# Moving the mix, norm and weight-split steps of a MetaFormer block between and along the engine queues

## The chip, the cores and the metric

The kernel runs on one core of a Trainium2 chip. The metric is the device time of one execution in microseconds (us). The engines have queues of their own that run in order and meet only by semaphores: TensorE (PE, matrix products and transposes), VectorE (DVE), ScalarE (ACT), GpSimd (POOL, which also issues the indirect DMAs) and SyncE (SP, which issues the other DMAs). "PEld" in a profile is the loading of weights into PE.

## The reference

The input x is (8, 512, 16, 16), which is 2048 tokens of 512 channels in 8 batches. It is layer-normed over the channels and multiplied by a gate per batch and channel, which comes from mean, maximum and standard deviation of each channel against their median, and this is added to x. Then each token is layer-normed and goes through one shared gated MLP and through one of 8 experts, chosen by a router (top 1):

```
x = x + conv_gate(ln_c(x))                      # gate: sigmoid(sum_k cfc * (stat - median)**3) per (batch, channel)
t = tokens(x);  n = ln_t(t)
logits = n @ router_w.T;  top, idx = top_k(logits, 1);  w = sigmoid(top)
routed = w * (silu(n @ w1[idx]) * (n @ v1[idx])) @ w2[idx]
shared = (silu(n @ sg.T) * (n @ su.T)) @ sd.T
out = t + routed + shared
```

All matrices are 512x512 and all data are float32.

## The kernel before

The 2048 tokens are 16 tiles of 128 (t = 0 to 15), tile t belongs to batch t // 2. Float32 products are made of a high and a low part of each operand (HI, LO; low = value - high), three matmuls for each product of parts. A weight set has three matrices, GATE, UP and DOWN; set 0 is the shared MLP, sets 1 to 8 are the experts. `w_parts` holds two sets at a time, `w_raw` is where the weights arrive by DMA.

The first 60 us compute the statistics, their median and the gates. The part that matters here follows.

Each tile goes through these steps, each on one engine:
- `norm_a(t)`, called `again(t)` for t >= 4 (ACT, L640): the channel-normed tile, written to one of four buffers `tiles[:, t % 4, :]`.
- mix: this times the gate, and x plus the product. For tiles 0 to 3 (`SINGLE` = 4) by DVE (L967, L969), for 4 to 15 by POOL's `mix_tile` (L494, L496), which raises `pool_mixed`.
- `measure(t)` (DVE, L979, L982): mean and variance of the mixed tile. For t >= 4 it waits for `pool_mixed`. It raises `stats_b`.
- `rstd_tile(t)` (POOL, L486, L488): two tiny instructions, eps and the power -0.5. It waits for `stats_b`.
- `norm(t)` (DVE, `norm_tile`: L996 for tiles 0 to 3, L993 for the others): the normed tile, back into `tiles`. It raises `xn_ready`; SP stores the tile to `xn_d`.
- `prepare(t)` (PE, L1429): four transposes into the PSUM bank `tx`. Then `turn_hi(t)` (ACT, L645) and `turn_lo(t)` (DVE, L1000) make the high and low part of the transposed tile, of which `xlo` counts the tiles.

The shared MLP works in two ways. Tiles 0 to 3 go one by one: gate product, up product, `silu_gate` (ACT, L652), `gated` (DVE, L1024), `transpose_h` (PE, L1436), `h_hi` (ACT, L662), `h_lo` (DVE, L1018), down product (PE, into bank `yb`), `add_shared` (DVE, L1029), which adds the result to x and raises `y_used`. Tiles 4 to 15 go in three quads of four tiles, with the chunks of hidden rows m = 4 to 15: `chunk_gate(m)`, `chunk_up(m)` (PE, L1507), `silu_gate`, `gated`, `chunk_hi` (ACT, L657), `chunk_lo` (DVE, L1013), and `quad_down` (PE, L1532). `chunk_gate(4)` waits until `xlo` has counted eight tiles. `spread_gate(b)` (PE, L1422) turns a gate into a PSUM bank, `store_gate` (ACT, L674) copies it out.

When the logits of all tiles are there, `choose` and `slots_of_tokens` (DVE, L1170 to L1195) find the expert and the slot of each token, with `rank` on PE between them; `place` and `fields` (DVE, L1199 to L1217) build the matrices for `fill_slots` (PE, L1650), and `slot_tables` (DVE, L1225 to L1234) the index tables that POOL's gathers wait for. Meanwhile PE works on the chunks 12 to 15. `block_experts` (DVE, L1246 to L1253) follows chunk 15.

The weights of the first expert (set 1, `at` = 0) are split by ACT (`split_hi`, L572, raises `whi`) and by DVE (`lo_of(k, 0)`, L1039, raises `wlo`). SP loads the next set into `w_raw` when `wlo` says that it is free. Behind `quad_down(3)` a loop runs over the blocks of routed tokens; nothing of it is changed.

The order of all this is written out by hand, once for each engine, in lists of calls.

Of the kernel before, what the change touches and what calls it, by code (L numbers as in the profile page):

```python
# [45 lines left out]
def program(nc, B, x_tok, conv_par, router, weights, xn_d, z_d, out):  # L46
# [12 lines left out]
    with ExitStack() as ctx:  # L59
# [341 lines left out]
        def _(pool):  # L401
# [88 lines left out]
            def mix_tile(t, u, batch):  # L490

                pool.wait_ge(a_again, t + 1)
                pool.wait_ge(gates_stored, batch - STORED_GATES.start + 1)
                pool.tensor_tensor(tiles[:, u, :], tiles[:, u, :], gate_rows(batch), ALU.mult).then_inc(pool_gated, 1)  # L494
                pool.wait_ge(pool_gated, t - SINGLE + 1)
                pool.tensor_tensor(x_sb[:, t, :], x_sb[:, t, :], tiles[:, u, :], ALU.add).then_inc(pool_mixed, 1)  # L496

            for t in range(NT):
                if SINGLE <= t + 1 < NT:
                    mix_tile(t + 1, (t + 1) % RING, (t + 1) // 2)  # L500
                rstd_tile(t, t % RING)

            pool.wait_ge(w_ready, 1)
            own(pool.tensor_tensor(route_w[:, :], powers[:, 3, 0:NT], route_w[:, :], ALU.pow))
            own(pool.tensor_scalar(route_w[:, :], route_w[:, :], 1.0, None, ALU.add))
            pool.tensor_tensor(route_w[:, :], route_w[:, :], powers[:, 2, 0:NT], ALU.pow).then_inc(w_ready, 1)

            def rows(table, b):
                return bass.IndirectOffsetOnAxis(ap=table[:, b:b + 1], axis=0)
# [60 lines left out]
        def _(act):  # L570
# [125 lines left out]
            def turn_hi(t):  # L696
                x_hi(t, x_parts(t, HI))

            def again(t):
                norm_a(t, t % RING)  # L700
# [5 lines left out]
            turn_hi(2)  # L706
            keep_logits(1)

            again(5)
            h_hi(0, 0)  # L710
            silu_gate(1, 1)
            turn_hi(3)
            again(6)
            keep_logits(2)
            keep_logits(3)

            h_hi(1, 1)
            silu_gate(2, 0)
            again(7)
            turn_hi(4)  # L720
            again(8)
            turn_hi(5)
            store_gate(6, mb)

            h_hi(2, 0)
            silu_gate(3, 1)
            again(9)
            turn_hi(6)
            turn_hi(7)
            store_gate(7, mb)  # L730

            h_hi(3, 1)
# [67 lines left out]
        def _(dve):  # L800
# [188 lines left out]
            def norm_tile(t, u):  # L989

                dve.wait_ge(rstd_b, t + 1)
                if t >= SINGLE:
                    dve.scalar_tensor_tensor(out=tiles[:, u, :], in0=x_sb[:, t, :], scalar=x1_mv[:, u, 0:1],  # L993
                                             in1=x1_rstd[:, u:u + 1].to_broadcast([P, C]), op0=ALU.subtract, op1=ALU.mult).then_inc(xn_ready, 1)
                    return
                dve.tensor_scalar(tiles[:, u, :], tile_of(x_sb, t), x1_mv[:, u, 0:1], x1_rstd[:, u:u + 1], ALU.subtract, ALU.mult).then_inc(xn_ready, 1)  # L996

            def x_lo(n, hi, lo):
# [53 lines left out]
            def norm(t):  # L1052
                norm_tile(t, t % RING)

            def measure(t):
                measure_tile(t, t % RING)
# [9 lines left out]
            norm(3)  # L1066
            h_lo(0, 0)
            gated(1, 1)
            norm(4)
            turn_lo(3)  # L1070
            measure(5)
            add_shared(0)
            norm(5)

            h_lo(1, 1)
            measure(6)
            gated(2, 0)
            turn_lo(4)
            norm(6)
            add_shared(1)  # L1080
            turn_lo(5)
            measure(7)

            h_lo(2, 0)
            norm(7)
            gated(3, 1)
            turn_lo(6)
            measure(8)
            turn_lo(7)
            add_shared(2)  # L1090

            h_lo(3, 1)
            take_logits(0)
# [204 lines left out]
            gated(14, 0)  # L1298
            chunk_lo(14)
            slot_tables()  # L1300
            lo_of(GATE, 0)
            lo_of(UP, 0)
            gated(15, 1)
            chunk_lo(15)
            block_experts()
# [40 lines left out]
        def _(pe):  # L1346
# [245 lines left out]
            transpose_h(2, 0)  # L1592
            up_product(3, 3, 1, 0, 0)
            prepare(6)
            down_product(2, 0, 0, 0, lambda: prepare(7))
            spread_gate(7)

            chunk_gate(4)
# [136 lines left out]
```

## Time and profile before

| | us |
|---|---|
| median of 3 runs (409.9 to 410.01) | 409.93 |
| the profiled execution | 409.93 |
| its span, first to last instruction | 408.0 |
| PE busy | 381.1 (93%) |
| DVE busy | 246.8 (60%) |
| POOL busy | 171.1 (42%) |
| ACT busy | 162.3 (40%) |

PE's share is an average over the start, where it is often idle, and the rest, where it is hardly ever. Times in the rows are from the start of the span. In a timeline an instruction's start and duration are given, and in brackets how long its engine had been idle and what ended that.

### The profile page before, as it was taken

To read this page: it belongs to the slowest core of one execution; us is meant where nothing else is said; L and a number is where in the kernel's file an instruction comes from. 1 tells how busy PE (TensorE), PEld (TensorE's weight loads), DVE (VectorE), ACT (ScalarE), POOL (GpSimd) and SP (SyncE) were. 2 spreads that over 40 slices of the span, in tenths; PEclk is the share of its full clock that TensorE was granted. 3 is DMA by queue.
4 is the path that set the end of the run, shared out by engine and by line. 5 is a ranking of instruction groups with operands and counts; after the bars stand their busy time and mean duration, and the time that the engine had idled before them with its cause. 6 is when DMAs were issued, how large, how long until landed. Compare 5 with 4: busy or idle time off the path is not lost.

```text
span 408.0 us, 6524 instructions
## 1 busy us (share of the span) xinstructions
PE 381.1 (93%) x1862; PEld 297.8 (73%) x1866; DVE 246.8 (60%) x443; ACT 162.3 (40%) x267; POOL 171.1 (42%) x210
## 2 busy tenths in 40 slices
PE   5875779999999999999898999999999999999994
PEld 2542247887778778778777888888888888888883
DVE  6997866856456525364789557556375654676222
ACT  4996853333423222321122643154264415354110
POOL 6787813665156420050060444426435442445201
PEclk9998889999999999999999999999999999999999
DMA  7900502112111611020054958726656773752200
GB/s 294 417 14 0 206 0 80 51 53 77 53 51 53 206 52 53 0 78 26 0 213 174 355 195 292 243 80 255 211 161 217 293 253 100 265 183 77 86 33 31
DMA packets 14763, 55.95 MB, mean 137 GB/s; under 512 B 2575, under 2 KB 2575, under 8 KB 11280
## 3 DMA queue, kind: packets, MB, share of 16 engines
q1 hardware_dynamic: 9936, 40.93, 27.9%
q0 software_dynamic: 4800, 14.69, 9.8%
q8 instruction: 14, 0.23, 0.2%
q14 instruction: 13, 0.11, 0.1%
HBM read 43.02 MB, written 13.63 MB: 139 GB/s over the span
## 4 chain that ended last, share of the span: by engine, by line
PE 79%; DVE 9%; ACT 6%; issue 3%; POOL 2%; DMA 1%; DVEq 0%; POOLq 0%; ACTq 0%
PE GU L1444 32%; PE yb L1444 15%; PE GU L1507 14%; PE tx L1429 4%; PE yb L1532 4%; PE th L1532 3%; PE th L1436 3%; ACT tiles L584 2%; DVE search_junk L914 2%; PE mb L1486 1%; ACT scratch L595 1%; ACT scratch L599 1%; DVE w_parts L1039 1%; DMA x_sb<-x_tok 1%; PE mb L1444 1%
## 5 line engine op out<-in xcount | busy, mean ns | idle before, releaser
L1444 PE MATMUL GU<-w_parts,xT 128*128 (+1 forms) x576 | 141.8, 395 | 0.0
L1444 PEld LDWEIGHTS GU<-w_parts,xT 128*128 128x128 f32 x576 | 105.9, 188 | 21.2
L522 POOL DMA_INDIRECT out<-x_sb,scatidx x20 | 37.2, 1860 | 95.5 <-DVE x_sb L1282 93.4
L1507 PE MATMUL GU<-w_parts 128*128 128x512 f32 x288 | 69.0, 394 | 0.0
L1444 PE MATMUL yb<-w_parts,hT 128*128 (+1 forms) x276 | 67.3, 391 | 0.0
L1507 PEld LDWEIGHTS GU<-w_parts 128*128 128x128 f32 x288 | 53.3, 188 | 11.3
L1039 DVE TENSOR_TENSOR w_parts<-w_raw,w_parts 128x2048 f32 (+1 forms) x24 | 54.9, 2289 | 7.0 <-issue 6.4
L1024 DVE TENSOR_TENSOR hidden<-hidden,GU 128x512 f32<-128x512 f32 x36 | 24.7, 687 | 56.9 <-PE GU L1507 28.3
L1444 PEld LDWEIGHTS yb<-w_parts,hT 128*128 128x128 f32 x276 | 51.4, 188 | 10.5
L662 ACT ACTIVATE hT<-th 128x512 fp32r<-128x512 f32 x24 | 14.3, 598 | 112.0 <-PE th L1436 112.0
L572 ACT ACTIVATE w_parts<-w_raw 128x2048 f32 (+1 forms) x24 | 45.2, 1910 | 4.1 <-issue 3.8
L513 POOL DMA_INDIRECT tiles<-xn_d,tokidx x20 | 21.8, 1092 | 30.4 <-DVE slotinfo L1234 24.6
L1018 DVE TENSOR_TENSOR hT<-th,hT 128x512 fp32r<-128x512 f32 x24 | 16.5, 689 | 27.4 <-ACT hT L662 27.4
L652 ACT ACTIVATE hidden<-GU 128x512 f32<-128x512 f32 x36 | 21.7, 602 | 27.6 <-PE GU L1507 26.8
L1352 PE MATMUL th<-ones_bf 128*128 128x512 bf16 x89 | 27.7, 450 | 5.0 <-POOL hidden L432 4.8
L1282 DVE SCALAR_TENSOR_TENSOR x_sb<-yb,slotinfo,x_sb 128x512 f32<-128x512 f32 x19 | 14.2, 749 | 25.9 <-PE yb L1444 25.9
L517 POOL DMA_INDIRECT x_sb<-z_d,tokidx x20 | 20.7, 1034 | 19.3 <-DMA z_d<-x_sb 13.5
L1429 PE MATMUL tx<-ident,tiles 128*128 128x128 f32 x140 | 21.0, 272 | 0.1
L645 ACT ACTIVATE w_parts<-tx 128x512 fp32r<-128x512 f32 x12 | 7.2, 599 | 32.7 <-PE tx L1429 32.7
L645 ACT ACTIVATE xT<-tx 128x512 fp32r<-128x512 f32 x23 | 13.7, 595 | 16.2 <-PE tx L1429 16.2
L1352 PEld LDWEIGHTS th<-ones_bf 128*128 128x128 bf16 x92 | 9.5, 110 | 13.7 <-POOL hidden L432 4.5
L1429 PEld LDWEIGHTS tx<-ident,tiles 128*128 128x128 f32 x140 | 16.7, 140 | 2.6 <-issue 0.5
(257 smaller groups left out, 475.0 us busy)
## 6 DMA issues: line engine op xcount, KB each, us to landing
w_raw<-weights SPq DMA_DIRECT2D x27, 1024.0 KB, 5.4
x_sb<-x_tok SPq DMA_DIRECT2D x8, 512.0 KB, 7.7
xn_d<-tiles SPq DMA_DIRECT2D x16, 256.0 KB, 2.0
z_d<-x_sb SPq DMA_DIRECT2D x16, 256.0 KB, 2.1
tiles<-xn_d,tokidx POOLq DMA_INDIRECT x20, 5.1
x_sb<-z_d,tokidx POOLq DMA_INDIRECT x20, 5.7
out<-x_sb,scatidx POOLq DMA_INDIRECT x20, 6.9
conv<-conv_par SPq DMA_DIRECT2D x1, 10.0 KB, 9.7
```

The costliest lines, as they stand in the source:

```text
L513: pool.indirect_dma_start(xg[:, b % RING, :], None, xn_d[:, :], rows(tokidx, b)).then_inc(xg_in[b % RING], 16)
L522: pool.indirect_dma_start(out[:, :], rows(scatidx, b), zg[:, b % RING, :], None, bounds_check=T - 1, oob_is_err=False).then_inc(o_out[b % ...
L572: act.activation(hi, raw, ACT.Copy).then_inc(whi, 1)
L645: act.activation(to, tx[:, :].rearrange("p (k t) -> p k t", k=KC), ACT.Copy).then_inc(xhi, 1)
L652: act.activation(hidden[:, parity, :], gu(parity, GATE), ACT.Silu).then_inc(silu, 1)
L1024: dve.tensor_tensor(hidden[:, parity, :], hidden[:, parity, :], gu(parity, UP), ALU.mult).then_inc(hid_ready, 1)
L1039: dve.tensor_tensor(lo, w_raw[:, k, :, :], hi.bitcast(F32), ALU.subtract).then_inc(wlo, 1)
L1352: pe.matmul(bank[:, :], ones_bf[:, :], ones_bf[:, 0:1].to_broadcast([P, C]), start=True, stop=True)
L1429: last = pe.transpose(tx[:, k * P:(k + 1) * P], src[:, k * P:(k + 1) * P], ident[:, :])
L1444: last = pe.matmul(dst, left[:, lp, kc, :], wset(q, k, wp, kc), start=(i == 0), stop=(i == 3 * KC - 1))
L1507: last = pe.matmul(dst, wset(0, which, wp, kc)[:, rows], x[:, xp, kc, :], start=(i == 0), stop=(i == 3 * KC - 1))
L1532: last = pe.matmul(bank[:, :], quad_h(i, hp)[:, t % QUAD * P:(t % QUAD + 1) * P], wset(0, DOWN, wp, i), start=(i == 0 and hp == HI and wp ...
```

## The change

- POOL: `mix_tile(t)` is called directly ahead of `rstd_tile(t)`; before, `mix_tile(t + 1)` was called ahead of `rstd_tile(t)`.
- POOL: the low parts of the GATE and UP matrices of set 1 are computed there, in eight pieces of 128x512, behind the routing weights; the two calls `lo_of(GATE, 0)` and `lo_of(UP, 0)` on DVE are gone.
- DVE: `norm_tile` uses the tensor_scalar form for all tiles.
- ACT: `again(5)` to `again(9)` stand later in the list; DVE: the calls for tiles 3 to 8 are in another order; PE: `prepare(7)` stands behind `down_product(2)` and no longer in its middle.

```diff
@@ POOL
             for t in range(NT):
-                if SINGLE <= t + 1 < NT:
-                    mix_tile(t + 1, (t + 1) % RING, (t + 1) // 2)
+                if t >= SINGLE:
+                    mix_tile(t, t % RING, t // 2)
                 rstd_tile(t, t % RING)
...
+            for k in (GATE, UP):
+                pool.wait_ge(whi, k + 1)
+                for kc in range(KC):
+                    low = pool.tensor_tensor(w_parts[:, 1, k, LO, kc, :], w_raw[:, k, kc, :],
+                                             w_parts[:, 1, k, HI, kc, :].bitcast(F32), ALU.subtract)
+                low.then_inc(wlo, 1)
@@ ACT
-            again(5)
             h_hi(0, 0)
             silu_gate(1, 1)
             turn_hi(3)
-            again(6)
+            again(5)
             keep_logits(2)
             keep_logits(3)
 
             h_hi(1, 1)
             silu_gate(2, 0)
+            again(6)
+            turn_hi(4)
+            turn_hi(5)
             again(7)
-            turn_hi(4)
-            again(8)
-            turn_hi(5)
             store_gate(6, mb)
 
             h_hi(2, 0)
             silu_gate(3, 1)
-            again(9)
+            again(8)
             turn_hi(6)
             turn_hi(7)
+            again(9)
             store_gate(7, mb)
@@ DVE, norm_tile
                 dve.wait_ge(rstd_b, t + 1)
-                if t >= SINGLE:
-                    dve.scalar_tensor_tensor(out=tiles[:, u, :], in0=x_sb[:, t, :], scalar=x1_mv[:, u, 0:1],
-                                             in1=x1_rstd[:, u:u + 1].to_broadcast([P, C]), op0=ALU.subtract, op1=ALU.mult).then_inc(xn_ready, 1)
-                    return
                 dve.tensor_scalar(tiles[:, u, :], tile_of(x_sb, t), x1_mv[:, u, 0:1], x1_rstd[:, u:u + 1], ALU.subtract, ALU.mult).then_inc(xn_ready, 1)
@@ DVE
             norm(3)
             h_lo(0, 0)
             gated(1, 1)
+            turn_lo(3)
             norm(4)
-            turn_lo(3)
+            add_shared(0)
+
             measure(5)
-            add_shared(0)
+            h_lo(1, 1)
             norm(5)
-
-            h_lo(1, 1)
-            measure(6)
             gated(2, 0)
             turn_lo(4)
+            measure(6)
+            add_shared(1)
             norm(6)
-            add_shared(1)
             turn_lo(5)
+
+            h_lo(2, 0)
             measure(7)
-
-            h_lo(2, 0)
-            norm(7)
             gated(3, 1)
             turn_lo(6)
+            norm(7)
+            add_shared(2)
             measure(8)
             turn_lo(7)
-            add_shared(2)
...
             slot_tables()
-            lo_of(GATE, 0)
-            lo_of(UP, 0)
             gated(15, 1)
@@ PE
             prepare(6)
-            down_product(2, 0, 0, 0, lambda: prepare(7))
+            down_product(2, 0, 0, 0)
+            prepare(7)
             spread_gate(7)
```

The first place is POOL's queue at tiles 3 and 4 (L486 and L488 are an rstd, L494 and L496 a mix). Before:

```order
L486 TENSOR_TENSOR x1_rstd<-x1_mv,eps 128x1 [waits stats_b]
L488 TENSOR_TENSOR x1_rstd<-x1_rstd,powers 128x1 [waits x1_eps]
L494 TENSOR_TENSOR tiles<-tiles,w_raw 128x512 [waits gates_stored,a_again]
L496 TENSOR_TENSOR x_sb<-x_sb,tiles 128x512 [waits pool_gated]
L486 TENSOR_TENSOR x1_rstd<-x1_mv,eps 128x1 [waits stats_b]
L488 TENSOR_TENSOR x1_rstd<-x1_rstd,powers 128x1 [waits x1_eps]
L494 TENSOR_TENSOR tiles<-tiles,w_raw 128x512 [waits gates_stored,a_again]
L496 TENSOR_TENSOR x_sb<-x_sb,tiles 128x512 [waits pool_gated]
```

These are rstd(2), mix(4), rstd(3), mix(5). POOL at the same place after the change, from rstd(2) on:

```order
L486 TENSOR_TENSOR x1_rstd<-x1_mv,eps 128x1 [waits stats_b]
L488 TENSOR_TENSOR x1_rstd<-x1_rstd,powers 128x1 [waits x1_eps]
L486 TENSOR_TENSOR x1_rstd<-x1_mv,eps 128x1 [waits stats_b]
L488 TENSOR_TENSOR x1_rstd<-x1_rstd,powers 128x1 [waits x1_eps]
L494 TENSOR_TENSOR tiles<-tiles,w_raw 128x512 [waits gates_stored,a_again]
L496 TENSOR_TENSOR x_sb<-x_sb,tiles 128x512 [waits pool_gated]
L486 TENSOR_TENSOR x1_rstd<-x1_mv,eps 128x1 [waits stats_b]
L488 TENSOR_TENSOR x1_rstd<-x1_rstd,powers 128x1 [waits x1_eps]
```

rstd(2), rstd(3), mix(4), rstd(4): the mix of tile 4 now stands behind the rstd of tile 3.

The second place is DVE's queue around down_product(2), between the gated product of tile 3 and the h_lo of tile 3. Before (L1024 gated, L1000 turn_lo, L979 and L982 measure, L1029 add_shared, L1018 h_lo):

```order
L1024 TENSOR_TENSOR hidden<-hidden,GU 128x512
L1000 TENSOR_TENSOR w_parts<-tx,w_parts 128x4x128
L979 BN_STATS bn_parts<-x_sb 128x6
L982 BN_AGGR x_mv<-bn_parts 128x2
L1000 TENSOR_TENSOR w_parts<-tx,w_parts 128x4x128
L1029 TENSOR_TENSOR x_sb<-x_sb,yb 128x512
L1018 TENSOR_TENSOR hT<-th,hT 128x512
```

DVE after the change, the same stretch, with norm(7) (L999) and with add_shared(2) (L1032) in it:

```order
L1027 TENSOR_TENSOR hidden<-hidden,GU 128x512
L1003 TENSOR_TENSOR w_parts<-tx,w_parts 128x4x128
L999 TENSOR_SCALAR tiles<-x_sb,x_mv,x_rstd 128x512
L1032 TENSOR_TENSOR x_sb<-x_sb,yb 128x512
L986 BN_STATS bn_parts<-x_sb 128x6
L989 BN_AGGR x_mv<-bn_parts 128x2
L1003 TENSOR_TENSOR w_parts<-tx,w_parts 128x4x128
L1021 TENSOR_TENSOR hT<-th,hT 128x512
```

add_shared(2), which reads the result of the down product, moved from behind turn_lo(7) to ahead of measure(8).

The third place is POOL's queue between the routing weights and the gathers. Before:

```order
L504 TENSOR_TENSOR route_w<-powers,route_w 128x16
L505 TENSOR_SCALAR route_w<-route_w 128x16
L506 TENSOR_TENSOR route_w<-route_w,powers 128x16
L513 DMA tiles<-xn_d,tokidx 128x512 x4
L517 DMA x_sb<-z_d,tokidx 128x512 x3
```

And POOL at that place after the change:

```order
L504 TENSOR_TENSOR route_w<-powers,route_w 128x16
L505 TENSOR_SCALAR route_w<-route_w 128x16
L506 TENSOR_TENSOR route_w<-route_w,powers 128x16
L511 TENSOR_TENSOR w_parts<-w_raw,w_parts 128x512 x8
L520 DMA tiles<-xn_d,tokidx 128x512 x4
L524 DMA x_sb<-z_d,tokidx 128x512 x3
```

Eight subtractions came in ahead of the gathers; on DVE the two instructions of L1039 between slot_tables and the gated product of chunk 15 are gone.

## Rows read from the trace of the kernel before

**Rows 1.** Windows: stretch: its length, busy us and instructions per engine, clock, DMA.
```profile
core 0: us, PE busy (x) PEld busy (x) DVE busy (x) ACT busy (x) POOL busy (x), PEclk, DMA share, GB/s
64.00:200.00 136.00, 135.68 (x678) 107.87 (x676) 74.45 (x139) 41.02 (x67) 49.50 (x55) 1.00 0.17 61
200.00:202.00 2.00, 0.60 (x8) 0.35 (x7) 2.00 (x5) 0.00 (x0) 0.00 (x0) 1.00 0.00 0
213.00:216.00 3.00, 1.56 (x7) 0.99 (x6) 2.83 (x15) 0.00 (x0) 0.05 (x1) 1.00 0.98 401
36.00:38.00 2.00, 0.00 (x0) 0.00 (x0) 1.03 (x2) 2.00 (x6) 2.00 (x2) 0.92 0.00 0
38.00:44.00 6.00, 5.60 (x16) 1.41 (x17) 5.15 (x19) 4.96 (x11) 6.00 (x6) 0.50 0.36 130
```

**Rows 2.** The chain that ended last: start us, us, engine, what it writes.
```profile
77.28 0.44 PE tx L1429 x4
...
98.03 1.39 PE yb L1444 x6
...
99.53 0.63 PE tx L1429 x4
...
101.98 2.77 PE GU L1507 x12
...
215.22 3.02 PE yb L1532 x12
```

**Rows 3.** Timeline of POOL, the mix of tile 5: start us, us, instruction.
```profile
75.39 1.29 POOL L494 TENSOR_TENSOR tiles<-tiles,w_raw 128x512 f32<-128x512 f32 x1
76.76 1.35 POOL L496 TENSOR_TENSOR x_sb<-x_sb,tiles 128x512 f32<-128x512 f32 x1
```

**Rows 4.** Timeline of DVE: norm(2), measure(4) and norm(3).
```profile
67.78 0.55 DVE L996 TENSOR_SCALAR tiles<-x_sb,x_mv,x_rstd 128x512 f32<-128x512 f32 x1 [0.35 <-POOL x_rstd L488]
...
74.45 0.70 DVE L979 BATCH_NORM_STATS2 bn_parts<-x_sb 128x6 f32<-128x512 f32 x1
...
75.46 1.50 DVE L996 TENSOR_SCALAR tiles<-x_sb,x_mv,x_rstd 128x512 f32<-128x512 f32 x1
```

**Rows 5.** Timelines of ACT and DVE: the high and low part of tile 7.
```profile
100.19 0.60 ACT L645 ACTIVATE w_parts<-tx 128x512 fp32r<-128x512 f32 x1 [1.53 <-PE tx L1429]
...
100.83 0.69 DVE L1000 TENSOR_TENSOR w_parts<-tx,w_parts 128x512 fp32r<-128x512 f32 x1 [0.56 <-ACT w_parts L645]
```

**Rows 6.** Timelines of POOL and DVE where both work on SBUF.
```profile
49.75 2.49 POOL L479 TENSOR_TENSOR w_parts<-w_raw,w_parts 128x512 fp32r<-128x512 f32 x2 [0.58 <-ACT w_parts L614]
...
90.09 1.28 POOL L494 TENSOR_TENSOR tiles<-tiles,w_raw 128x512 f32<-128x512 f32 x1
...
90.16 1.76 DVE L993 SCALAR_TENSOR_TENSOR tiles<-x_sb,x_mv,x_rstd 128x512 f32<-128x512 f32 x1 [0.81 <-POOL x_rstd L488]
```

**Rows 7.** Timelines of POOL and DVE from the choice of the expert on.
```profile
174.53 2.91 POOL L504 TENSOR_TENSOR route_w<-powers,route_w 128x16 f32<-128x16 f32 x1 [17.94 <-DVE route_w L1172]
...
177.89 2.93 POOL L506 TENSOR_TENSOR route_w<-route_w,powers 128x16 f32<-128x16 f32 x1
...
174.68 0.29 DVE L1175 TENSOR_TENSOR tiles<-tiles,rev 128x128 f32<-128x128 f32 x1
...
181.78 0.17 DVE L1185 TENSOR_SCALAR stats_rows<-stats_rows 128x8 f32<-128x8 f32 x1
...
189.47 0.69 DVE L1024 TENSOR_TENSOR hidden<-hidden,GU 128x512 f32<-128x512 f32 x1 [4.36 <-PE GU L1507]
...
194.94 0.69 DVE L1024 TENSOR_TENSOR hidden<-hidden,GU 128x512 f32<-128x512 f32 x1 [0.72 <-PE GU L1507]
```

**Rows 8.** Timelines of PE and DVE around chunk 15.
```profile
202.62 5.71 PE L1507 MATMUL GU<-w_parts 128*128 128x512 f32 x24
...
205.05 4.68 DVE L1039 TENSOR_TENSOR w_parts<-w_raw,w_parts 128x2048 fp32r<-128x2048 f32 x2
209.65 0.68 DVE L1024 TENSOR_TENSOR hidden<-hidden,GU 128x512 f32<-128x512 f32 x1
...
214.47 0.69 DVE L1029 TENSOR_TENSOR x_sb<-x_sb,yb 128x512 f32<-128x512 f32 x1
```

## The prediction

> **What bounds the kernel now.** I read the windows first. Between 64 and 200 us TensorE (PE) is busy 135.68 of 136 us at full granted clock [rows 1], so nothing that only makes another engine shorter can gain there; an order that makes PE wait once loses there. Behind 200 us PE has two holes: 0.60 us busy of 200 to 202, and 1.56 us of 213 to 216 [rows 1]. The chain of waits says the same: pieces of PE follow each other, and where PE really had to wait, the piece behind the wait is longer, because the start of the pipeline is exposed: four transposes take 0.63 us at 99.53 against 0.44 at 77.28, and a product of 12 matmuls takes 3.02 us at 215.22 against 2.77 at 101.98 [rows 2]. So a wait costs its length and some 0.2 us more. The question for each edit is whether it makes a wait in the full stretch, and whether it fills a hole.
>
> **Part A, the order on POOL (mix_tile).** Before, POOL mixes tile 4 ahead of the rstd of tile 3; after the change it first does rstd(3), and that waits for measure(3) on VectorE (DVE). On DVE the order at this place is unchanged: measure(3), measure(4), norm(3), h_lo(0). So measure(4) now waits for a mix that starts only behind rstd(3), and norm(3), which PE's prepare(3) needs, is queued behind it. Where the mix of tile 4 will lie is where the mix of tile 5 lies now: 75.39 to 76.76 + 1.35 = 78.11 us [rows 3]; DVE is idle then, nothing disturbs it, so about 78.1. From the first instruction of measure(4) to the start of norm(3) passes 75.46 - 74.45 = 1.0 us, and norm(3) itself, which took 1.50 us because POOL's multiply began 0.07 us before it, takes 0.55 us when POOL is quiet, as at 67.78 [rows 3, 4]. That gives 78.1 + 1.0 + 0.55 = 79.65, and some 0.1 for the handover: prepare(3) starts at about 79.8 and ends 0.63 later at 80.4, where it ended at 77.28 + 0.44 = 77.72 before [rows 2]. Behind norm(3) on DVE are h_lo(0), ready before these transposes end, and gated(1), which PE wants a product later. **A = +2.7 us** (2.6 to 2.8), with PE idle for 2.5 us.
>
> I followed the tiles 4 to 6 with everything moved by 2.7. ScalarE (ACT) now normalises tiles 5 to 8 one PE step later, and POOL mixes them later still, but prepare(4), (5) and (6) come with more than 1 us in hand; no second wait before tile 7. The collision of norm with POOL's multiply goes away at some tiles, and may turn up at norm(7), which starts within 0.1 us of POOL's add of tile 8; even then it is covered by the wait of part B. The two stores of z and xn that SP issues here only follow.
>
> **Part B, prepare(7) and turn_lo(7).** Before, prepare(7) stands in the middle of down_product(2); it is moved behind it. That takes away a small wait and the exposed 0.63, but chunk_gate(4) needs the low part of tile 7, which is made on ACT and DVE after these transposes. The shortest way is the 0.64 us from ACT's start at 100.19 to DVE's at 100.83, and 0.69 more [rows 5]. There is a longer one: on DVE add_shared(2) now stands ahead of measure(8) and turn_lo(7), and it waits for the end of down_product(2). That product starts at 98.03, and undisturbed ends 2.77 later at 100.8 [rows 2], plus A 103.5. Then DVE needs 0.6 (add_shared(2), as DVE's instructions of 0.69 follow each other), 0.95 (measure(8), by the 1.0 above), 0.69 (turn_lo(7)): 105.75. PE has nothing else to do after the transposes of tile 7 and gate 7, some 0.9 us; it is idle for 1.4 us, starts chunk_gate(4) at 105.8 and needs 3.02: 108.8. Before it ended at 101.98 + 2.77 = 104.75, plus A 107.45. **B = +1.35 us**; by the short way (tile 7 turned at 103.95, 0.03 + 0.64 + 0.69) it would be 0.9, so 0.9 to 1.4.
>
> **Tiles 8 to 15.** POOL gives each rstd earlier and each mix later. The mix of tile t+1 starts behind rstd(t), ends 2.7 us later, and DVE asks for it a PE step of about 6 us after measure(t). No wait. norm as tensor_scalar is 0.2 us shorter (0.55 against the 0.75 of the old form alone), all beside PE: nothing.
>
> **Part C, the low parts of set 1 on POOL.** Eight subtractions of 128x512, 1.25 us each by the row at 49.75 [rows 6], start when POOL's last power ends, 177.89 + 2.93 = 180.8 [rows 7], and end near 191. POOL has nothing to do until the slot tables, so its own time is hidden. SP can ask for the weights of set 2 some 20 us earlier; nothing of PE waits for them there. But DVE is at that time in slots_of_tokens, a chain of 13 small instructions in which each waits for the one before. Do the two disturb each other? In the rows they do: norm(6), alone 0.75 us, took 1.76 at 90.16 because POOL's 128x512 multiply had begun at 90.09; it ended 0.55 us after the multiply [rows 6]. So a DVE instruction of that kind stands still until POOL's is over. Of the 13, nine read two tensors in SBUF or are scalar operations and casts from SBUF to SBUF (L1185 to L1188, L1190, L1192 to L1195). Against it stands one pair: DVE's L1175 at 174.68 took 0.29 us although POOL's power was running from 174.53 for 2.91 [rows 7]; but that one works on 16 elements and computes most of its time.
>
> If all nine are held, each waits for one of POOL's, at 1.28 us apiece with a little for the handover. The first asks at 181.78 [rows 7] and is let go at 182.2, the eighth at 191.1, the ninth finds POOL done: the chain ends at 191.4. add_shared(11) follows, and gated(12) starts at 192.0 instead of 189.47, 2.5 late. gated(13) has 0.72 us of idle time ahead of it at 194.94 [rows 7]; so 1.8 arrives at the end of fields, for which PE waits in its hole between 200 and 202 [rows 1]. **C = +1.8 us**. Where only the three or so with two tensors are held, 3 x 1.1 = 3.3 us vanish in the 4.36 us of idle time before 189.47 [rows 7], and C is 0. Ends: 0 to 2.5. Below nothing it can't go, since the work taken from DVE lies behind PE's wait. I take 1.8, since the row nearest in kind to POOL's new instructions is the one at 90.09.
> The Trainium skill ("SBUF — State Buffer", section "SBUF: two separate sides") says that a DVE instruction in a two-port mode or with two SBUF inputs and a GpSimd one exclude each other for the whole instruction. The row at 90.16 agrees with it, the one at 174.68 does not; by that rule C is 1.8, without it 0.
>
> **Part D, DVE without these two.** They took 4.68 us at 205.05, and gated(15) could start only at 209.65, while its product was over at 202.62 + 5.71 = 208.33 [rows 8]. Everything from there, chunk_lo(15), block_experts and add_shared(12) at 214.47 [rows 8], comes 1.3 earlier; PE starts its product at 213.9 instead of 215.22. What is late next is the same add_shared(12), now 0.1 us behind the end of the bank it reads, so no more is to be had. **D = -1.3 us**. Behind it comes the loop over the routed blocks, 12 matmuls after 12 on PE, of which nothing is changed.
>
> **The sum.** 2.7 + 1.35 + 1.8 - 1.3 = +4.55. The profiled execution took 409.93 us with a span of 408.0; 1.93 us lie around it, and 409.93 is also the median. 408.0 + 4.55 + 1.93 = **414.5 us**.
>
> **Rivals.** (1) DVE's small instructions are not held by POOL's: C = 0, 409.93 + 2.75 = **412.7**. For it: the row at 174.68. Chance 0.28. (2) The clock. After 36 to 38 us with PE idle the granted clock was 0.50, its lower level, from 38 to 44 [rows 1]. A's idle 2.5 us, followed by transposes and a short router product, is longer than the holes at 200 and 213, at which the clock stayed 1.00 [rows 1]. At the lower level (1.2 GHz) PE does half: 3 to 6 us of it cost 1.5 to 3, so **416.0 to 417.5**. Against it: PE is full right ahead of this wait. Chance 0.15. (3) The other side: the two holds on DVE do not bind. If measure(4) and add_shared(2) pass before PE asks for prepare(3) and chunk_gate(4), A is 0, B is -0.3 (the interrupted product), C 0 and D -1.3: 409.93 - 1.6 = **408.3**. It decides from where the holds together cost less than D. For it speaks only that norm gets shorter; against it, that mix(4) can't start before rstd(3), by the code. Chance 0.04, and 0.03 for holds and gains that cancel. (4) That the change does not do what it says can't be here: each count of the semaphores has one engine that raises it.
>
> **How the numbers follow.** The forecast has 0.50 and is the predicted time. The range reaches from below (1), with B at 0.9, to the nearer half of (2): 412.2 to 416.6. About 0.2% of this time is what a measurement can tell from none; only (3) and the cancelling case are not slower by that: faster 0.04, same 0.03, slower 0.93.
>
> **What would show it.** A: an idle PE of about 2.5 us ahead of the transposes of tile 3, DVE idle at its first instruction of measure(4). B: 1.4 us of idle PE ahead of chunk_gate(4), with turn_lo(7) right behind measure(8). C: POOL's eight subtractions at about 185 to 195 us of the new clock, the small instructions of DVE at over 1 us each, and PE's hole at the slots grown from 1.4 to 3.2 us. D: the hole after the first two tiles of the last quad at 0.2 us. The clock at 1.00 in all of them. It is wrong if a wait turns up in tiles 8 to 15, or the clock falls.

## The result, and the profile after

The changed kernel takes **416.43 us** (median of 4 runs, 415.91 to 417.06); the kernel before, on the same chip, 409.94 (409.90 to 410.01). The ratio is 1.0158, 95% interval 1.0141 to 1.0176: slower by 6.5 us. The forecast was 414.5 with a range of 412.2 to 416.6. So the sign and the range hold, but the forecast case is 1.9 us short, and what came is the second rival: the clock fell. The profiled execution took 416.99 us, 7.1 more than the one of before, with a span of 415.0 against 408.0.

The page's head, busy times and chain of the changed kernel:

```profile
PE 381.6 (92%) x1862; PEld 297.9 (72%) x1866; DVE 245.1 (59%) x441; ACT 161.8 (39%) x267; POOL 176.7 (43%) x218
...
PE 74%; DVE 13%; ACT 6%; issue 4%; POOL 2%; DMA 1%; DVEq 0%; POOLq 0%; ACTq 0%
```

On the profile page of the kernel before PE had 79% of the chain and DVE 9%. Some four points of the span went from PE to DVE: PE waits more, but this does not say where. The waits of PE say where (engine, line, what it waited for: us in total, times, longest):

```profile
PE mb L1652 <- DVE scratch L1220: 3.0, 1, 3.0
PE tx L1430 <- DVE tiles L999: 2.3, 1, 2.3
...
PE GU L1508 <- DVE w_parts L1003: 1.0, 1, 1.0
...
PE yb L1533 <- DVE x_sb L1032: 0.3, 1, 0.3
```

These are parts C, A, B and D in this order. The wait at the slots was 1.4, the second and third were not there, and the last was 1.4. The chain that ended last shows how each came about (start us, us, engine, what it writes):

```profile
74.09 0.19 POOL x_rstd L486
...
76.24 1.28 POOL x_sb L496
...
77.61 0.71 DVE bn_parts L986
...
78.59 0.44 DVE tiles L999
...
79.07 0.66 PE tx L1430 x4
79.73 0.98 PE th L1474 x8
80.71 3.95 PE yb L1445 x12
...
102.94 1.48 DVE tiles L999
104.43 0.57 issue
...
105.97 0.59 DVE w_parts L1003
106.60 3.02 PE GU L1508 x12
...
208.04 1.18 PE mb L1652 x16
209.22 7.17 PE GU L1508 x24
...
222.06 3.06 PE yb L1533 x12
```

rstd(3), the mix of tile 4, measure(4), norm(3), and only then prepare(3): the hold of part A, link by link. At 102.94 come norm(7), add_shared(2) (the 0.57 of issue), measure(8), turn_lo(7), then chunk_gate(4): part B. But two pieces of PE are too long without any wait in them: a product of 12 matmuls takes 3.95 us at 80.71, where [rows 2] have 2.77 and, behind a wait, 3.02; and 24 matmuls take 7.17, where [rows 8] have 5.71 (by the timeline, 7.35 after). The windows give the reason (stretch: its length, busy us and instructions of PE, PEld, DVE, ACT and POOL; granted clock, DMA share, GB/s):

```profile
50.00:64.00 14.00, 9.43 (x57) 6.02 (x56) 10.63 (x34) 7.60 (x14) 3.66 (x6) 1.00 0.05 19
...
79.00:80.00 1.00, 0.93 (x8) 0.75 (x9) 1.00 (x3) 0.23 (x1) 0.61 (x2) 0.83 0.12 45
80.00:83.00 3.00, 3.00 (x13) 2.52 (x12) 1.35 (x3) 1.21 (x3) 1.78 (x2) 0.50 0.40 152
...
210.00:212.00 2.00, 2.00 (x6) 1.51 (x6) 1.32 (x9) 0.00 (x0) 0.17 (x1) 0.50 0.00 0
...
230.00:396.00 166.00, 166.00 (x807) 138.74 (x806) 94.75 (x95) 67.01 (x76) 70.00 (x53) 1.00 0.57 201
```

Behind the wait of part A, and again behind that of part C, the granted clock is 0.50, the lower of its two levels (1.2 GHz), while PE is full. From 230 us on PE is busy all 166 us at full clock, as before: the loop gives and takes nothing.

**Why part C came.** The timelines of POOL and then of DVE where POOL makes its eight low parts:

```profile
185.61 10.06 POOL L511 TENSOR_TENSOR w_parts<-w_raw,w_parts 128x512 fp32r<-128x512 f32 x8
...
186.27 0.29 DVE L1187 TENSOR_REDUCE stats_rows<-tiles 128x8 f32<-128x128 f32 x1
186.59 0.33 DVE L1188 TENSOR_SCALAR stats_rows<-stats_rows 128x8 f32<-128x8 f32 x1
186.96 1.22 DVE L1189 TENSOR_TENSOR_SCAN stats_rows<-ones,stats_rows 128x8 f32<-128x8 f32 x1
...
190.69 0.29 DVE L1192 TENSOR_TENSOR tiles<-mb,tiles 128x128 f32<-128x128 f32 x1
191.02 1.01 DVE L1193 TENSOR_TENSOR tiles<-tiles 128x128 f32<-128x128 f32 x1
```

An instruction on 8 elements a row takes 1.22 us, one POOL instruction long; before, the step of that size at this place (L1185) took 0.17 [rows 7]. The reduction (L1187) and the one that reads the PSUM bank mb (L1192) are not held.

To add up, each place is measured from the first gate/up product of tile 0, at 63.76 us before and 63.24 after, since the profiled executions differ in the part ahead of it by something that has nothing to do with the change (last section). "Later" is against before:

| place | before | after | later | step |
|---|---|---|---|---|
| transposes of tile 3 end | 13.96 | 16.49 | +2.53 | A |
| gate product of chunk 4 ends | 40.99 | 46.38 | +5.39 | clock 1.57, B 1.29 |
| routed slots' first matmul | 137.89 | 144.80 | +6.91 | C 1.59, tiles 8 to 15 -0.07 |
| product behind the slots starts | 151.46 | 158.82 | +7.36 | clock 1.68, D -1.23 |

### The profile page after: what moved, and what is told of

Same layout as the page of the kernel before. It is cut to its first block, busy times and chain, and to the rows that moved or that the text cites. A ratio compares the mean times of both kernels' runs of the same rounds, so it can differ in the third digit from the quotient of the medians.

```text
span 415.0 us, 6528 instructions
## 1 busy us (share of the span) xinstructions
PE 381.6 (92%) x1862; PEld 297.9 (72%) x1866; DVE 245.1 (59%) x441; ACT 161.8 (39%) x267; POOL 176.7 (43%) x218
## 4 chain that ended last, share of the span: by engine, by line
PE 74%; DVE 13%; ACT 6%; issue 4%; POOL 2%; DMA 1%; DVEq 0%; POOLq 0%; ACTq 0%
PE GU L1445 30%; PE yb L1445 15%; PE GU L1508 13%; PE tx L1430 4%; PE yb L1533 4%; PE th L1437 2%; PE th L1533 2%; ACT tiles L591 2%; DVE search_junk L921 1%; PE mb L1487 1%; ACT scratch L602 1%; ACT scratch L606 1%; DMA x_sb<-x_tok 1%; PE mb L1445 1%; DVE x_sb L1032 1%
## 5 line engine op out<-in xcount | busy, mean ns | idle before, releaser
L1508 PE MATMUL GU<-w_parts 128*128 128x512 f32 x288 | 70.6, 400 | 1.0 <-DVE w_parts L1003 1.0
L1445 PE MATMUL yb<-w_parts,hT 128*128 (+1 forms) x276 | 68.2, 396 | 0.0
L1508 PEld LDWEIGHTS GU<-w_parts 128*128 128x128 f32 x288 | 54.4, 192 | 13.0 <-DVE w_parts L1003 1.2
L1445 PEld LDWEIGHTS yb<-w_parts,hT 128*128 128x128 f32 x276 | 52.4, 191 | 10.8
L1042 DVE TENSOR_TENSOR w_parts<-w_raw,w_parts 128x2048 f32 (+1 forms) x22 | 50.3, 2289 | 7.0 <-issue 6.4
L1353 PE MATMUL th<-ones_bf 128*128 128x512 bf16 x89 | 25.4, 418 | 5.0 <-POOL hidden L432 4.8
L520 POOL DMA_INDIRECT tiles<-xn_d,tokidx x20 | 19.2, 962 | 21.9 <-DVE slotinfo L1237 16.2
L486 POOL TENSOR_TENSOR x_rstd<-x_mv,eps 128x1 f32<-128x1 f32 x16 | 3.2, 203 | 56.1 <-DVE x_mv L989 56.1
```

What stands on the lines that cost most here:

```text
L1042: dve.tensor_tensor(lo, w_raw[:, k, :, :], hi.bitcast(F32), ALU.subtract).then_inc(wlo, 1)
L1353: pe.matmul(bank[:, :], ones_bf[:, :], ones_bf[:, 0:1].to_broadcast([P, C]), start=True, stop=True)
L1445: last = pe.matmul(dst, left[:, lp, kc, :], wset(q, k, wp, kc), start=(i == 0), stop=(i == 3 * KC - 1))
L1508: last = pe.matmul(dst, wset(0, which, wp, kc)[:, rows], x[:, xp, kc, :], start=(i == 0), stop=(i == 3 * KC - 1))
```

## The experiments

Every kernel was timed in five rounds beside the kernel before (median 410.0 to 410.1 us on those days, single executions 409.5 to 411.3).

**1. The order on POOL alone.** The kernel before with `mix_tile(t)` ahead of `rstd_tile(t)`:

```diff
-                if SINGLE <= t + 1 < NT:
-                    mix_tile(t + 1, (t + 1) % RING, (t + 1) // 2)
+                if t >= SINGLE:
+                    mix_tile(t, t % RING, t // 2)
```

> The kernel before with POOL's new order alone: mix(t) directly ahead of rstd(t). Theory: norm(3) is held behind measure(4), which waits for a mix that POOL starts only after rstd(3); PE waits 2.5 us ahead of prepare(3) and its clock falls to the lower level behind that wait, +2.5 and +1.6 us, 414.0 us. Rival 1: the clock fell in the changed kernel for another reason (the loads of ACT and POOL at that time), and stays at 1.00 here: 412.5. Rival 2: the wait comes from the new order of the calls on ACT and DVE and not from POOL's: 409.9. In the theory tiles 8 to 15 bring no wait, so nothing but this place differs.

Measured: 414.1 us (412.54 to 414.6), ratio 1.0094 [1.0077, 1.0111]. The profiled execution is the shortest one, 412.54. Its chain:

```profile
79.21 0.44 DVE tiles L996
...
79.70 0.66 PE tx L1429 x4
...
80.95 2.81 PE yb L1444 x12
```

and a window of it:

```profile
80.00:84.00 4.00, 4.00 (x31) 3.21 (x30) 3.35 (x5) 1.45 (x3) 3.20 (x3) 1.00 0.35 131
```

The same wait is there (tile 3 is turned 2.52 us later from the common start), but the clock stays at 1.00 and the product takes 2.81. 412.54 is 409.93 + 2.6, part A with nothing else. The other four executions, not profiled, are at 413.7 to 414.6; their median distance, 1.6, is what the clock cost in the changed kernel. So A is shown; that these four differ by the clock behind this wait is inferred, since the kernel before spreads over 1.6 us by itself (409.51 to 411.13 beside this run).

**2. The low parts on POOL alone.** POOL's eight subtractions come in and the two `lo_of` calls of DVE go, nothing else:

```diff
+            for k in (GATE, UP):
+                pool.wait_ge(whi, k + 1)
+                for kc in range(KC):
+                    low = pool.tensor_tensor(w_parts[:, 1, k, LO, kc, :], w_raw[:, k, kc, :],
...
             slot_tables()
-            lo_of(GATE, 0)
-            lo_of(UP, 0)
             gated(15, 1)
```

> The kernel before with the low parts of GATE and UP of set 1 moved to POOL, and nothing else. Theory: nine small instructions of slots_of_tokens are held by POOL's eight of 128x512, the chain of DVE arrives 1.6 us later at the end of fields, PE's hole there grows from 1.4 to 3.0 us and the clock falls behind it for some 3.4 us (+1.7), and the freed DVE gives back 1.2: 409.9 + 1.6 + 1.7 - 1.2 = 412.0 us. Rival: without the earlier waits of the changed kernel the clock stays up: 410.3 us. If the small instructions weren't held: 408.7 us.

Measured: 412.28 us (411.36 to 412.4), ratio 1.004 [1.0026, 1.0054]. The small instructions of DVE are at 1.2 us again, PE waits 3.0 us at the slots, and the clock falls behind it. A window, and then the chain:

```profile
204.00:207.00 3.00, 3.00 (x17) 2.62 (x15) 2.10 (x11) 0.63 (x1) 0.00 (x0) 0.50 0.00 0
```

```profile
203.56 1.78 PE mb L1655 x16
205.34 6.52 PE GU L1512 x24
```

From the common start the slots come 1.4 later, and the product behind them starts 1.8 later: C 1.4, clock 1.6, D -1.2. That is the expectation step by step (1.6, 1.7, -1.2). C and D without the clock would have been 410.2, the figure of the first rival; no execution came so low (the lowest is 411.36).

**3. prepare(7) alone.**

```diff
-            down_product(2, 0, 0, 0, lambda: prepare(7))
+            down_product(2, 0, 0, 0)
+            prepare(7)
```

> The kernel before with prepare(7) moved behind down_product(2) on PE, and nothing else. Theory: on DVE turn_lo(7) is still ahead of add_shared(2), so the short way decides: transposes, 0.64 us of ACT, 0.69 of DVE; chunk_gate(4) starts 0.9 us late: 410.8 us, against 1.3 in the changed kernel. The 0.4 between them is then add_shared(2) and measure(8) ahead of turn_lo(7). Rival: the transposes in the middle of the product cost as much as the wait that replaces them: 409.9 us.

Measured: 411.02 us (410.52 to 412.18), ratio 1.0024 [1.0012, 1.0035]. The chain goes the short way: PE tx at 100.92, ACT at 101.39, DVE at 102.02, the gate product at 102.77 for 3.02. From the common start chunk_gate(4) ends 0.89 later. That bounds B from below: 0.9 on PE's order alone, 1.3 where DVE's order is changed as well.

**4. DVE's low parts only moved on.** The two stay on DVE but stand behind add_shared(12):

```diff
-            lo_of(GATE, 0)
-            lo_of(UP, 0)
             gated(15, 1)
...
             add_shared(12)
+            lo_of(GATE, 0)
+            lo_of(UP, 0)
             block_table()
```

> The kernel before with the two low parts left on DVE but moved behind block_experts and add_shared(12). Theory: gated(15) starts as soon as its product is over, and PE's wait ahead of the last two tiles of the third quad shrinks from 1.4 to 0.2 us; PE needs the parts only some 8 us later: 409.9 - 1.3 = 408.6 us. Rival: the two of 2.3 us now hold up turn_lo of the first routed tile and the stores of z that the gathers wait for: 409.9 us or more.

Measured: 414.1 us (413.48 to 415.14), ratio 1.009 [1.0073, 1.0106]. A plain miss, at a place that neither the theory nor the rival had named. The timeline of DVE, and then the chain:

```profile
209.55 0.69 DVE L1024 TENSOR_TENSOR hidden<-hidden,GU 128x512 f32<-128x512 f32 x1 [3.33 <-PE GU L1507]
...
214.99 4.68 DVE L1039 TENSOR_TENSOR w_parts<-w_raw,w_parts 128x2048 fp32r<-128x2048 f32 x2
...
221.31 0.68 DVE L1029 TENSOR_TENSOR x_sb<-x_sb,th 128x512 f32<-128x512 f32 x1
```

```profile
222.05 4.60 PE th L1532 x12
```

gated(15) did start as soon as its product was over, so the gain of part D is real; but the 4.68 us now stood ahead of the block table and of add_shared(13), for which PE waits. The 12 matmuls behind that wait took 4.60 us: the clock again (0.57 in the mean of 222 to 226). Work taken off a path must be asked once more what it stands ahead of.

**5. Does the clock carry the rest?** The changed kernel with matmuls of no use where PE waits; their results are thrown away, and the computation is the same:

```diff
             up_product(1, 1, 1, 0, 0)
+            keep_warm(11, yb)
             prepare(3)
...
             chunk_up(14)
+            pe.wait_ge(y_used, 11)
+            keep_warm(14, yb)
             fill_slots()
```

> The changed kernel with matmuls that nobody reads in two of PE's waits: 11 of 128x512 bf16 into yb ahead of prepare(3), 14 ahead of fill_slots. The waits themselves stay as long. Theory: behind both waits the clock fell to its lower level and cost 1.6 and 1.7 us in the profiled execution of the changed kernel; with PE busy in them it stays at 1.00, so 416.4 - 3.2 = 413.2 us, and the executions lie closer together. Rival: the fall has nothing to do with PE's idle time (the port, the weights arriving, the routing on POOL), and the clock falls all the same: 416.4 us.

Measured: 414.84 us (414.56 to 416.23), ratio 1.0122 [1.0106, 1.0138]; 416.43 for the changed kernel. The chain, and then a window:

```profile
77.22 2.41 PE yb L1353 x11
79.63 0.60 PE tx L1430 x4
...
80.82 2.80 PE yb L1445 x12
...
208.19 5.54 PE GU L1508 x24
```

```profile
206.00:214.00 8.00, 8.00 (x47) 6.24 (x46) 3.77 (x15) 1.23 (x2) 2.58 (x3) 1.00 0.12 35
```

Tile 3 is turned no earlier than in the changed kernel (16.50 from the common start, 16.49 there), so the wait itself is untouched; but the products behind it are back at 2.80 and 5.54, the clock at 1.00. At the product behind the slots the kernel is 3.15 us ahead of the changed one (155.67 against 158.82): the two falls cost 1.57 + 1.68 = 3.25, and this shows their price. It is one profiled execution, and other waits were followed by 1.00 without such matmuls (last section), so it does not show alone that they kept the clock up. For that speaks that four of the five executions (414.56 to 414.99) lie below every one of the changed kernel; the fifth, not profiled, took 416.23. The profiled execution (414.99) kept only 2.0 of the 3.15: it began 0.5 later, and lost 0.6 in the loop, most of it at an issue gap of PE at 361 us whose reason stays open. The median gained 1.6 of the 3.2 expected, half way to the rival.

**6. The changed kernel with POOL's old order.** The edit of experiment 1 taken back.

> The changed kernel with POOL's order alone put back to that of before. Theory: the wait ahead of prepare(3) and the fall of the clock behind it go, 2.5 and 1.6 us; the other waits stay: 416.4 - 4.1 = 412.3 us. Rival: the late again(t) on ACT makes POOL's old order bad in its turn, and part of the 4.1 comes back as a wait at tiles 5 to 8: 413.5 us or more.

Measured: 414.29 us (413.17 to 416.87), ratio 1.0115 [1.0089, 1.0141]. The rival holds by the trace. The profiled execution is the shortest of six (413.17); three others, not profiled, took 415.2 to 416.9, which stays open. The wait ahead of prepare(3) is gone, but the chain has a new one, behind the mix of tile 6:

```profile
87.99 1.29 POOL x_sb L496
...
89.51 0.56 POOL x_rstd L488
...
91.98 0.63 PE tx L1430 x4
```

The order of the lists of DVE and ACT in the change was made for POOL's new order: with POOL's old one, rstd(5) stands behind the mix of tile 6, which waits for an `again(6)` that now comes later. So chunk_gate(4) still ends 2.84 later, of which B is 1.3.

**7. The lists of ACT, DVE and PE alone.** The kernel before with those three orders and norm as tensor_scalar, POOL as before:

```diff
@@ ACT
-            again(5)
...
-            again(6)
+            again(5)
...
@@ DVE
...
+            add_shared(2)
             measure(8)
             turn_lo(7)
-            add_shared(2)
...
```

> The kernel before with the new order of calls on ACT, DVE and PE for tiles 3 to 8 and with norm as tensor_scalar; POOL's order and the low parts of set 1 as before. Theory: add_shared(2) and measure(8) now stand ahead of turn_lo(7) on DVE, so the wait ahead of chunk_gate(4) is 1.3 us instead of the 0.9 of the run with PE's edit alone: 411.2 us, 0.2 to 0.4 above that run. Rival: with POOL's old order and ACT's later again(t), rstd(t) waits for a mix of tile t+1 that itself comes late, and a new wait turns up ahead of prepare(5) to (7): 412.5 us or more.

Measured: 412.73 us (412.13 to 412.82), ratio 1.0063 [1.005, 1.0076]: the same new wait at tile 5, from the other side. Experiments 1, 6 and 7 say together that POOL's order and the three lists each cost 2.5 to 3 us alone by the traces, the clock left out, and that the changed kernel pays for POOL's at tile 3 and for the lists only at tile 7.

**8. Is the hold on DVE all of part A?** The changed kernel with measure(4) behind norm(3), h_lo(0) and gated(1):

```diff
             measure(3)
-            measure(4)
             norm(3)
             h_lo(0, 0)
             gated(1, 1)
+            measure(4)
             turn_lo(3)
```

> The changed kernel with one move on DVE: measure(4) behind norm(3), h_lo(0) and gated(1) instead of ahead of them. Theory (the wait ahead of prepare(3) is norm(3) queued behind measure(4), and the clock's fall is a consequence of that wait): both go, 416.4 - 2.5 - 1.6 = 412.3; TensorE reaches prepare(3) with 0.4 to 0.5 us of ordinary issue and the clock stays at the upper level around 80 us. Rival: the wait only moves one tile or two on, to norm(4) or to the route of tile 4, and the time stays within 1 us of 416.4; between them lies the case that the wait goes and the next one grows by half, 414.3, as it did when the Pool order was put back.

Measured: 414.36 us (six runs: 411.75, 411.95, and four of 414.32 to 414.65), ratio 1.0098 [1.0079, 1.0117]. The chain of the profiled execution (411.75), and then two windows behind the wait at the slots:

```profile
77.42 0.44 PE tx L1430 x4
...
78.44 2.81 PE yb L1445 x12
```

```profile
204.00:206.00 2.00, 1.38 (x18) 1.34 (x19) 1.30 (x4) 0.63 (x1) 0.00 (x0) 1.00 0.00 0
206.00:208.00 2.00, 2.00 (x11) 1.63 (x10) 1.79 (x10) 0.00 (x0) 0.00 (x0) 1.00 0.00 0
```

One line moved, and A is 0 (tile 3 turned at 13.90 from the common start, 13.96 before), with no wait in its place: the mechanism is shown. B is 1.27, C 1.5, D -1.2 there, sum 1.6; behind the slots, where PE waits 3.0 us as in the changed kernel, this execution's clock did not fall. The four executions at 414.4 are 2.6 above it, and by them the median is that of the case between theory and rival (414.3), though the trace shows no larger next wait. One fall would be 1.7 of the 2.6; they were not profiled, so what they lost is open.

**9. All holds taken away.** Experiment 8, with add_shared(2) behind turn_lo(7) again, and POOL's low parts placed so that they don't meet the slots' instructions: three ahead of the last power, five behind it.

```diff
+            for i in range(0, 3):
+                low_of_set1(i)
             pool.tensor_tensor(route_w[:, :], route_w[:, :], powers[:, 2, 0:NT], ALU.pow).then_inc(w_ready, 1)
+            for i in range(3, 8):
+                low_of_set1(i)
```

> The kernel of the run before, with add_shared(2) behind turn_lo(7) again and the low parts of the powers placed on Pool beside the powers (three ahead of the last, five behind it) with no two of them left on DVE. Theory: no wait ahead of prepare(3) (0), the short way of about 0.9 ahead of prepare(7), no held slot instructions (0), gated(15) earlier (-1.3): 409.9 + 0.9 - 1.3 = 409.5, level with before. Rival: the waits of the reordered first tiles come back elsewhere, as they did with the Pool order put back: 411 or more.

Measured: 411.25 us (410.54 to 412.05), ratio 1.0029 [1.0016, 1.0042]. By time the rival, by trace the theory's sum: from the common start the product behind the slots begins at 151.45 us, before at 151.46, and no wait came back elsewhere, but the common start itself came at 65.04 instead of 63.76. One term differs: B is 1.26 and not the 0.9 expected, as norm(7), itself held by POOL (1.51 us), ends 0.1 behind the product, and then the short way follows. C is -0.1, D -1.2.

**10. That placing alone, on the kernel before.** DVE's two `lo_of` calls go, and POOL has three low parts ahead of the last power and five behind it.

> The kernel before with the eight low parts of set 1 on POOL in stretches where DVE has no instruction that they could hold: three between the first two and the last of the routing weights' instructions (178 to 182 us), five behind the last (185 to 191 us). Theory: the small instructions of slots_of_tokens meet POOL's power, which held none of them before, and one of POOL's subtractions at most; PE's hole at the slots stays 1.4 us, the one ahead of the last two tiles shrinks by 1.3: 408.6 us. Rival: what the freed DVE gives is lost again, as with the two parts moved within DVE (414.1 us): 409.9 us or more.

Measured: 409.61 us (408.57 to 410.77), before that day 410.04; ratio 0.9984 [0.9973, 0.9996]. The timelines of POOL and DVE, and then a window ahead of them:

```profile
182.71 2.93 POOL L518 TENSOR_TENSOR route_w<-route_w,powers 128x16 f32<-128x16 f32 x1
...
183.04 0.17 DVE L1200 TENSOR_TENSOR_SCAN stats_rows<-ones,stats_rows 128x8 f32<-128x8 f32 x1
...
183.98 0.29 DVE L1204 TENSOR_TENSOR tiles<-tiles 128x128 f32<-128x128 f32 x1
```

```profile
50.00:64.00 14.00, 10.89 (x48) 6.72 (x47) 9.47 (x31) 7.46 (x13) 3.87 (x6) 0.76 0.05 19
```

The same instructions of DVE that took 1.2 us beside POOL's subtractions take 0.17 beside POOL's power. D comes in full: the product behind the slots starts 1.32 earlier from the common start. The median shows only 0.4 of it. The profiled execution (410.03) reached the common start 1.2 us later than that of before (last section); whether this holds for the others isn't shown, but the shortest executions differ by 1.1 (408.57 against 409.71).

**11. That, and the fields written earlier.** The three fixed fields of the slots right behind `choose()`, the five with weights behind `add_shared(11)`, and POOL's last five low parts wait for them:

```diff
             choose()
+            fixed_fields()
...
             add_shared(11)
+            weight_fields()
             gated(12, 0)
```

> The kernel before with the low parts on Pool (three ahead of the last power, five behind it, DVE's two of gate and up gone) and the fields of the slots written in two halves: the three fixed ones right behind choose, the five weighted ones behind add_shared(11), with Pool's last five low parts waiting for them. Theory: DVE reaches the slots 1.3 us earlier, so the hole ahead of the slots' products shrinks from 1.4 to about 0.1, beside the 1.3 of gated(15): 409.9 - 1.3 - 1.3 = 407.3. Rival: Pool's five now run beside the instructions of DVE behind the slots and hold them, and only the 1.3 of gated(15) stays: 408.6.

Measured: 409.01 us (407.76 to 410.08), ratio 0.997 [0.9958, 0.9981]; the best of all, and faster than both kernels, though above the theory (407.3) and the rival (408.6); the profiled execution took 408.40 and reached the common start 0.5 later than that of before. From the common start the slots come 1.01 and the product behind them 2.18 us earlier (149.28). The theory had 1.3 and 2.6: DVE's comparison of 128x2048 behind the fields now meets POOL's five (3.38 us at 192.31 against 2.29 alone in the changed kernel), which is the rival's mechanism at a third of its size.

**12. norm as tensor_scalar alone.**

> The kernel before with norm written as tensor_scalar in all tiles and nothing else. Theory: as long an instruction as the one before (0.5 us alone), so no change: 409.9, within 0.2%. Rival: the other form collides differently with Pool's 128x512 ones and moves one wait of the first tiles: 408.5 or 411.5.

Measured: 410.02 us (409.59 to 410.31), ratio 1.0001 [0.9992, 1.0009]. Nothing, as forecast; but the instruction is shorter (0.54 us against 0.75 alone) and not as long as before, and this lies beside PE.

## Why the prediction was right where it was, and where it was not

- **Part A, forecast +2.7, measured +2.53.** The chain is the one that was worked out, and experiment 8 takes it away by moving one call. The size is 0.17 high: the mix of tile 4 ended at 77.52, not at 78.1, since the profiled execution began 0.52 earlier; from the common start the mix came as it was forecast, and from the start of norm(3) to PE's transposes passed 0.48 us (78.59 to 79.07) instead of 0.65.
- **Part B, forecast +1.35, measured +1.29.** The long way over add_shared(2) came as described, though norm(7), held by POOL (1.48 us), ended at the same time as the product, so either would have held. The statement that such a collision would be covered was right, but for that reason experiment 9 had 1.26 where I expected the short way's 0.9.
- **Tiles 8 to 15, forecast nothing, measured -0.07; norm's form, forecast nothing.** Both right; experiment 12 shows the second.
- **Part C, forecast +1.8, measured +1.59.** The rule of holding, taken from the one row at 90.16 [rows 6], is right. Of the nine instructions named, seven waited for most or all of a POOL instruction, the first only for the rest of one (0.33), the last found POOL done. gated(12) came 2.3 us late instead of 2.5, and the 0.72 us ahead of gated(13) [rows 7] took their part. The Trainium skill ("SBUF — State Buffer", section "SBUF: two separate sides") speaks of an exclusive lock held for the whole instruction; the trace agrees for POOL's 128x512 subtractions (0.17 us becomes 1.22), and not for its powers, beside which 0.17 stays 0.17 (experiment 10). So rival 1, which rested on the row at 174.68, fell because that row shows another kind of POOL work.
- **Part D, forecast -1.3, measured -1.23.** Right. Experiments 10 and 11 show it without the rest.
- **The clock, forecast unchanged, measured +1.57 and +1.68.** This is the step that failed. The likeliest case said that the clock stays at 1.00; rival 2 (0.15) had it falling behind the wait of part A, for 1.5 to 3 us. It fell there, and once more behind the wait at the slots, which the rival did not name. The price of a fall was within the rival's bounds, at the low end. The argument against it, that PE is full right ahead of the wait, carried nothing: in both places PE was full ahead. What spoke for it was in the rows: the two holes at which the clock had held were of 1.4 us, and the new ones are of 2.3 to 3.0. I should have given this rival about half of the chances, as the holes were longer than anything that the trace showed to be harmless. Experiment 5 shows the cost: with the clock at 1.00 behind both waits 3.15 us are back. That the waits bring the falls rests on where they were seen (last section), and why a wait is followed by a fall in one execution and not in another stays open.

The sum of the steps by the table is 2.53 + 1.29 - 0.07 + 1.59 - 1.23 = 4.1 without the clock, where 4.55 was forecast; the two falls add 3.25, and the earlier start takes 0.5. The profiled execution's distance of 7.1 is thus accounted for to 0.2.

## What to carry to other kernels

Price a new wait on TensorE as its length plus the clock: where it is longer than any hole at which the trace shows the clock holding, the case that the clock falls is a likely one, and each wait needs it asked apart. When work goes to POOL, look at what DVE does beside it, down to its smallest instructions; a chain of tiny dependent ones suffers most, since each waits for a whole one of POOL's. An order over several engines is one thing: parts of it taken alone were each slower than before, and what made the gain of experiment 11 (1 us) was not the new order but the low parts on POOL, placed where DVE hardly needs the memory, and the earlier fields.

## What the runs showed of the hardware

- The clock's fall is not certain for a given wait. Waits of 2.3 to 3.4 us in a full stretch were followed by 0.50 in four places (both of the changed kernel, one of experiment 2, and the longest, of experiment 4), and by 1.00 in three (experiment 1 at 79.7, experiment 8 at 204.6, experiment 6 at 206). Nowhere else between 64 and 400 us was the clock below 0.99, in any of the fourteen profiles; waits of 1.0 to 1.4 us were never followed by a fall. A fall cost 1.6 to 1.7 us each time. One profile shows one draw of this, so the spread of the runs has to be looked at too: 412.54 to 414.6 in one kernel.
- The part ahead of 64 us has such falls of its own. From 50 to 64 us the granted clock was 1.00 in the changed kernel, 0.88 in the kernel before and 0.76 in experiment 10, and the first gate/up product came at 63.24, 63.76 and 64.96 (65.04 in experiment 9, also at 0.76). No code of that part differs. So one profiled execution can lie 1.8 us from another by its start alone, which can hide gains of the size of part D, and places were compared from a common start.
- POOL's subtractions of 128x512 let DVE's instructions of two SBUF inputs, its scalar operations and its casts wait until they were over, even at 8 elements a row; DVE's reduction and those that read a PSUM bank passed at 0.29, and POOL's powers on 128x16 (2.9 us) held none of them.
